# Cross-attention layer on eight cores: seven of 28 softmax tiles scaled by ScalarE, and a new order of work on four engines

## The chip, the cores and the metric

The kernel runs on all 8 cores of one Trainium2 chip. The batch of 32 is split into four entries a core; the cores don't talk to each other. The time is the device time in microseconds of the slowest core.

## The reference, cut to what matters

Two cross-attention stages over the same context `ctx` (32 x 1500 x 128), applied to `x` (32 x 56 x 256). In the kernel the first is "layer 0", the second "layer 1".

```python
# layer 0
p = ctx @ W_mem.T                                   # 256 wide
attn = softmax(x @ p.T / sqrt(256))
c = attn @ p
gate = sigmoid(concat(x, c) @ W_gate.T + b_gate)
x = rmsnorm(x + gate * c) * norm_w
# layer 1: 16 heads of 64
q = layernorm(x) @ Wq / 8
k, v = split(ctx @ Wkv)
sim = where(mask, q @ k.T, -3.4e38)                 # mask True: key takes part
x = x + tanh(attn_gate) * (softmax(sim) @ v) @ Wo
x = x + tanh(ff_gate) * gelu(layernorm(x) @ W1) @ W2
```

The mask of layer 1 is True only in the last quarter of the keys at most (it marks the padded keys), so that the usual path scores the last 375 keys of an entry alone.

## The kernel before, in words

**Tiling.** A core's four entries form two halves `h` of two entries. Layer 0 is done per half, in three chunks `c` of 500 keys: scores (`scores0`, line 1288), maxima (`maxima0`, line 801), exponentials (`exp0`, line 456), transposes (`probs0_T`, line 1295), contexts (`contexts0`, line 1316), the gate (`gate_rows`, line 1328, `gate_bias`, lines 1333 and 1334, `gate_z`, line 1346, `gate_m`, line 1349), then on VectorE `gated`, `fused`, `scaled`, `spread`, `variance` (line 895) and `hat` (line 900, the rows less their mean, times a power computed by GpSimd's `row_scale`, line 362). `rows1` (line 1353) transposes these rows on TensorE, `rows_in` (line 905 on VectorE for one half of the columns, line 507 on ScalarE for the other) takes them out of PSUM, and `queries1` (line 1368) and `absorb` (line 1382) make the queries, already multiplied by the key weights. Layer 0 of half 0 gates layer 1 of half 0 in this way, and so for half 1, whose contexts are computed in between tiles of half 0.

**Layer 1** runs over 28 tiles `n`: entry `b = n // 7`, each of 128 (head, query) rows by 375 keys. A tile goes through TensorE `score_tile` (three matmuls, lines 1396 to 1398: values are split into a high and a low part that TensorE multiplies at its fast rate), VectorE `masked` (line 926, adds the mask and takes the extreme), ScalarE `exp_tile` (line 531, with row sums), VectorE `reciprocals` (line 932, two tiles at a time) and `normalise` (line 937, the tile times its reciprocals, in place), TensorE `probs_T` (line 1409, three transposes), ScalarE `probs_hi` (line 540, the high part) and VectorE `probs_lo` (line 943, the low part). Groups of two or three tiles are then multiplied with the context by `attend` (lines 1424 to 1426) and taken out by ScalarE `outputs_in` (line 545). After the tiles of a half come `values` (line 1440), `values_in` and `values_lo` (lines 551 and 948), `attention_out` (lines 1454 to 1456), `residual` (line 962), GpSimd's `stats2` (line 370), `hat2` (line 972), `rows2` (line 1353 again), `hidden` (line 1471), the GELU and `feed_forward_out` (lines 1483 to 1485). The high and low parts of the weights are made on the way: `output_hi`/`output_lo` (lines 570 and 955), `second_hi`/`second_lo` (lines 577 and 984). GpSimd makes the low parts of the context, `context_lo` (line 329) and `values_lo` (line 337), the mask bias (line 342) and zeroes pads (`value_pads`, line 352, `hidden_pads`, lines 347 and 348).

**What sets the order.** Each engine has a queue written out by hand: lists of such calls in a `fast()` function and ahead of it. An engine runs its list strictly in order, and each call first waits on semaphores that other engines count up. PSUM banks and a ring of 8 probability tiles bound how far an engine can run ahead: `probs_T(n)` waits for `probs_lo(n - 3)`, `masked(n)` for `probs_T(n - 8)`, `score_tile(n)` for `masked(n - 2)`. All loads stand on SP's queue; three of them wait, the one of `w2` for `context_lo(1)`. The wait that the change rewrites is in `probs_T`:

```python
pe.wait_ge(v_prob, n + 1)
```

## Time and profile before

| | |
|---|---|
| median of three runs | 114.12 us |
| the three runs | 113.27 to 114.34 us |
| the profiled execution | 113.24 us |
| its span, slowest core (core 7) | 111.4 us |
| spans of the eight cores | 110.2 to 111.4 us |
| TensorE (PE) busy | 105.2 us, 94% |
| its weight loads (PEld) | 94.0 us |
| VectorE (DVE) busy | 78.5 us, 70% |
| ScalarE (ACT) busy | 66.3 us, 60% |
| GpSimd (POOL) busy | 20.7 us, 19% |
| granted TensorE clock | 1.00 on every core |

The profile is of one execution, on its slowest core. Its own time, 113.24 us, is 1.84 us above its span: what lies ahead of the first and behind the last instruction. Times in rows are microseconds from the start of the span unless ns is said. L with a number is a line of the kernel before.

### The profile page before, as it was taken

The numbers are of one execution on the slowest core, as the hardware profiler recorded it, in microseconds if no ns is written. First come the engines' busy times: TensorE is split into PE (matmuls) and PEld (weight loads), VectorE is DVE, ScalarE is ACT, GpSimd is POOL, SyncE is SP. The second block draws the span as 40 slices with busy tenths as digits, with TensorE's granted clock in tenths as the row PEclk, the third lists the DMA queues.
The fourth block names the chain that finished last, engine by engine and source line by source line (L and its number), as shares of the span: only waits on it lengthen the run. The fifth ranks groups of instructions, "written<-read, shape, count | busy, mean of one in ns | idle before, by whom it ended". The sixth has DMA issues, their size and how long they took to land.

```text
span 111.4 us, 2446 instructions; the slowest of 8 cores (110.2 to 111.4 us)
## 1 busy us (share of the span) xinstructions
PE 105.2 (94%) x854; PEld 94.0 (84%) x854; DVE 78.5 (70%) x217; ACT 66.3 (60%) x167; POOL 20.7 (19%) x35
## 2 busy tenths in 40 slices
PE   6999999977999999999999999999999989999980
PEld 6975788425998888999999899899999969999970
DVE  0355876484139989999999699999997668751420
ACT  5004762205877779596996679979596376245400
POOL 6000060051998000029700000000000040300000
PEclk9999999999999999999999999999999999999999
DMA  3989999999715503700007300000000000000011
GB/s 58 295 275 300 326 304 311 334 336 358 260 56 156 221 6 91 291 0 0 0 0 250 132 0 0 3 6 0 0 3 0 6 0 0 0 3 6 3 53 53
DMA packets 3338, 12.52 MB, mean 112 GB/s; under 512 B 373, under 2 KB 762, under 8 KB 2938
## 3 DMA queue, kind: packets, MB, share of 16 engines
q1 hardware_dynamic: 3322, 12.32, 34.4%
q8 instruction: 8, 0.13, 0.6%
q14 instruction: 8, 0.07, 0.2%
HBM read 12.06 MB, written 0.26 MB: 111 GB/s over the span
## 4 chain that ended last, share of the span: by engine, by line
PE 92%; DVE 3%; issue 1%; POOL 1%; ACT 0%; DVEq 0%; ACTq 0%
PE ps L1409 9%; PE ps L1368 7%; PE ps L1471 6%; PE ps L1396 5%; PE ps L1288 5%; PE ps L1316 5%; PE ps L1424 4%; PE ps L1398 4%; PE ps L1397 4%; PE ps L1425 4%; PE ps L1426 4%; PE ps L1246 4%; PE ps L1382 4%; PE ps L1295 3%; PE ps L1276 2%; PE ps L1454 2%
## 5 line engine op out<-in xcount | busy, mean ns | idle before, releaser
L531 ACT ACTIVATE ctxT<-ctxT,cmin 128x375 f32<-128x375 f32 x28 | 16.9, 606 | 1.8 <-DVE cmin L926 1.8
L943 DVE TENSOR_TENSOR pT_lo<-ps,pT_hi 125x384 fp32r<-125x384 f32 x28 | 14.4, 548 | 1.7 <-ACT pT_hi L540 1.5
L926 DVE CUSTOM_DVE_ANT_0 ctxT<-ps,mbias 128x375 f32<-128x375 f32 x28 | 14.6, 542 | 1.3 <-issue 0.8
L540 ACT ACTIVATE pT_hi<-ps 125x384 fp32r<-125x384 f32 x28 | 12.5, 488 | 2.4 <-PE ps L1409 1.6
L1409 PE MATMUL ps<-ident,ctxT 128*125 128x128 f32 x84 | 12.0, 274 | 0.0
L1424 PE MATMUL ps<-pT_hi,cn_hi 125*128 125x256 f32 (+1 forms) x36 | 11.6, 321 | 0.1
L1409 PEld LDWEIGHTS ps<-ident,ctxT 128*125 128x125 f32 x84 | 11.2, 187 | 0.2
L1425 PE MATMUL ps<-pT_lo,cn_hi 125*128 125x256 f32 (+1 forms) x36 | 10.8, 300 | 0.0
L1426 PE MATMUL ps<-pT_hi,cn_lo 125*128 125x256 f32 (+1 forms) x36 | 10.8, 300 | 0.0
L937 DVE TENSOR_SCALAR ctxT<-ctxT,rsum 128x375 f32<-128x375 f32 x28 | 10.4, 408 | 0.2
L1396 PE MATMUL ps<-cT_hi,q_hi 128*128 128x376 f32 x28 | 10.4, 372 | 0.0
L1398 PE MATMUL ps<-cT_hi,q_lo 128*128 128x376 f32 x28 | 9.4, 334 | 0.0
L1397 PE MATMUL ps<-cT_lo,q_hi 128*128 128x376 f32 x28 | 9.3, 334 | 0.0
L370 POOL TENSOR_TENSOR small<-small,neg_half 128x1 f32<-128x1 f32 x2 | 1.5, 740 | 40.3 <-DVE small L967 40.3
L545 ACT ACTIVATE oT<-ps 128x256 f32<-128x256 f32 (+1 forms) x12 | 5.0, 419 | 5.4 <-PE ps L1426 5.2
L1368 PE MATMUL ps<-lnT,wq 128*128 128x112 f32 x64 | 7.5, 276 | 0.7 <-ACT lnT L507 0.7
L1368 PEld LDWEIGHTS ps<-lnT,wq 128*128 128x128 f32 x64 | 7.4, 192 | 0.9 <-issue 0.9
L1471 PE MATMUL ps<-ffT,wq 128*128 128x112 f32 x64 | 7.6, 274 | 0.0
L1471 PEld LDWEIGHTS ps<-ffT,wq 128*128 128x128 f32 x64 | 7.4, 192 | 0.0
L456 ACT ACTIVATE p<-ps,m 128x500 f32<-128x500 f32 x3 | 2.0, 679 | 8.6 <-DVE m L801 8.6
L1424 PEld LDWEIGHTS ps<-pT_hi,cn_hi 125*128 125x128 f32 x36 | 6.8, 189 | 0.4 <-issue 0.2
L1288 PE MATMUL ps<-ctxT,q0T 128*64 128x500 f32 x24 | 6.4, 606 | 0.6 <-issue 0.6
(152 smaller groups left out, 250.0 us busy)
## 6 DMA issues: line engine op xcount, KB each, us to landing
ctxT<-in_ctxt SPq DMA_DIRECT2D x6, 500.0 KB, 9.5
ctx<-in_ctx SPq DMA_DIRECT2D x2, 768.0 KB, 20.1
wq<-in_wq SPq DMA_DIRECT2D x2, 512.0 KB, 16.7
ctxT<-in_w SPq DMA_DIRECT2D x1, 1024.0 KB, 7.0
wo<-in_wo SPq DMA_DIRECT2D x1, 1024.0 KB, 5.9
wq<-in_w SPq DMA_DIRECT2D x1, 1024.0 KB, 6.0
ctx<-in_nat SPq DMA_DIRECT2D x1, 512.0 KB, 9.8
wkT<-in_wkt SPq DMA_DIRECT2D x1, 512.0 KB, 17.9
```

The lines of the kernel that those rows point to most:

```text
L531: nc.scalar.activation(v, v, ACT.Exp, bias=cmin[:, n:n + 1], scale=-1.0, accum_out=sums[:, n:n + 1]).then_inc(a_exp, 1)
L926: v.tensor_tensor_reduce(out=sc[:, n % RING, :], in0=ps[:, SB[n % 2], ODD:ODD + CH], in1=mbias[:, b, :], scale=-1.0, scalar=-NEG, op0=ALU. ...
L943: v.tensor_tensor(pT_lo[0:KP, u % 2, :, cols], transposed(n), pT_hi[0:KP, u % 2, :, cols].bitcast(fp32), ALU.subtract).then_inc(v_pT, 1)
L1368: ins = mm(ps[:, QB[h][k], i * T:(i + 1) * T], wq[:, k, t, i * 128:(i + 1) * 128], lnT[:, t, :], start=(t == 0), stop=(t == DT - 1))
L1396: mm(bank, q_hi[:, b, cols], cT_hi[:, b, :], start=True, stop=False)
L1397: mm(bank, q_hi[:, b, cols], cT_lo[:, b, :], start=False, stop=False)
L1398: mm(bank, q_lo[:, b, cols], cT_hi[:, b, :], start=False, stop=True).then_inc(pe_s, 1)
L1409: ins = tr(ps[0:KP, TBANK + n % TB, t * 128:(t + 1) * 128], sc[:, n % RING, t * KP:(t + 1) * KP], ident[:, :])
L1424: mm(ps[:, OB, 0:w], cn_hi[0:KP, b, t, :], hi, start=(t == 0), stop=False)
L1425: mm(ps[:, OB, 0:w], cn_hi[0:KP, b, t, :], lo, start=False, stop=False)
L1426: ins = mm(ps[:, OB, 0:w], cn_lo[0:KP, b, t, :], hi, start=False, stop=(t == KT - 1))
L1471: ins = mm(ps[:, W1B[h][k], i * T:(i + 1) * T], w1[:, t, f * 128:(f + 1) * 128], ffT[:, t, :], start=(t == 0), stop=(t == DT - 1))
```

## The change

Seven tiles (3, 7, 11, 17, 20, 23 and 25) lose their `normalise` on VectorE and get one on ScalarE, which does the same multiplication as a copy with a scale; `probs_T` waits on the count of the engine that scaled its tile. `context_lo(0)` gets a wait on the scaling of layer 0's softmax weights. The four lists are rearranged. The arithmetic, the tiles, the loads and the instruction count are the same. In the diff a line of "..." marks what is left out; the long lists are cut to what the prediction speaks of.

```diff
+    ACT_NORMS = (3, 7, 11, 17, 20, 23, 25)
...
# GpSimd: context_lo
                 pool.wait_ge(a_cT, h + 1)
+                if h == 0:
+                    pool.wait_ge(v_v3, 1)
...
# GpSimd: the list
+            values_lo(0)
             context_lo(0)
             stats(0)
-            norm_scale(0)
             row_scale(0)
             mask_bias(0)
             mask_bias(1)
+            mask_bias(2)
+            norm_scale(0)
             context_lo(1)
-            values_lo(0)
-            mask_bias(2)
...
                 norm_scale(1)
+                value_pads(pe_s, TILES)
                 stats2(0)
-                value_pads(pe_s, TILES)
+                stats2(1)
                 hidden_pads(pe_o, len(GROUPS))
-                stats2(1)
...
# ScalarE: new
+            def normalise(n):
+                act.wait_ge(v_rs, n // 2 + 1)
+                nc.scalar.activation(sc[:, n % RING, :], sc[:, n % RING, :], ACT.Copy,
+                                     scale=rsum[:, n:n + 1]).then_inc(a_prob, 1)
...
# ScalarE: start of fast()
-                values_hi(1)
                 exp_tile(0)
                 exp_tile(1)
                 exp_tile(2)
                 exp_tile(3)
-                second_hi(0)
-                second_hi(1)
+                exp_tile(4)
+                exp_tile(5)
                 probs_hi(0)
                 probs_hi(1)
-                exp_tile(4)
-                exp_tile(5)
+                probs_hi(2)
+                values_hi(1)
+                normalise(3)
                 exp_tile(6)
-                probs_hi(2)
+                gate(1)
+                probs_hi(3)
                 exp_tile(7)
...
# ScalarE: end of the attention
                 outputs_in(10)
                 outputs_in(11)
                 values_in(1, 0)
-                rms(1)
-                second_hi(3)
                 values_in(1, 1)
                 rows2_in(0)
+                rms(1)
...
# ScalarE: ahead of fast()
             exp0(0, 0)
+            context_hi(0)
             context_in(0, 0)
+            context_in(1, 0)
             exp0(0, 1)
-            context_in(1, 0)
-            context_hi(0)
...
+            gate_rows_in()
             rows_in(0)
-            context_hi(1)
-            gate_rows_in()
             exp0(1, 0)
+            queries_in(0, 0)
             exp0(1, 1)
-            queries_in(0, 0)
             exp0(1, 2)
             queries_in(0, 1)
             queries_hi(0, 0, 0)
             queries_hi(0, 0, 1)
             queries_hi(0, 1, 0)
             queries_hi(0, 1, 1)
+            context_hi(1)
             probs0_in(1, 1)
...
# VectorE: end of the attention
                 residual(0)
+                second_lo(0)
                 hat2(0)
                 values_lo(1, 0)
                 values_lo(1, 1)
+                second_lo(1)
                 rows2_in(0)
-                second_lo(0)
-                second_lo(1)
                 second_lo(2)
+                second_lo(3)
                 residual(1)
-                second_lo(3)
                 hat2(1)
...
# VectorE: ahead of fast()
             variance(0)
+            hat(0)
             maxima0(1, 0)
-            hat(0)
+            rows_in(0)
             maxima0(1, 1)
-            rows_in(0)
             maxima0(1, 2)
...
# TensorE: probs_T
-                pe.wait_ge(v_prob, n + 1)
+                if n in ACT_NORMS:
+                    pe.wait_ge(a_prob, ACT_NORMS.index(n) + 1)
+                else:
+                    pe.wait_ge(v_prob, n + 1 - sum(m < n for m in ACT_NORMS))
...
# TensorE: ahead of fast()
             gate_m(0)
+            gate_rows(1)
             scores0(1, 0)
-            gate_rows(1)
             scores0(1, 1)
-            scores0(1, 2)
             gate_bias(1)
             rows1(0)
+            scores0(1, 2)
             queries1(0, 0, 0)
...
# TensorE: the tiles, as an example of the moves there
-                score_tile(8)
+                gate_z(1)
+                gate_m(1)
                 probs_T(3)
-                gate_z(1)
                 probs_T(4)
-                gate_m(1)
                 attend(0)
                 probs_T(5)
+                score_tile(8)
+                score_tile(9)
                 probs_T(6)
                 attend(1)
```

Over the rest of the attention the lists of TensorE, VectorE and ScalarE are rearranged in the same small steps: a `masked`, `exp_tile`, `probs_lo` or `score_tile` goes a place or a few up or down, `output_lo(0)` goes from behind `masked(11)` to behind `normalise(10)`, and `hidden(1, 1, 1)` one place ahead of `feed_forward_out(0, 1)`. In the new list each `normalise` of ScalarE stands close behind the `exp_tile` or `probs_hi` calls of the tiles just ahead of it: `normalise(20)` behind `probs_hi(18)`, for instance.

## Rows read from the trace of the kernel before

**Rows 1.** The page's part 1: busy time of each engine, its share, instructions.

```profile
PE 105.2 (94%) x854; PEld 94.0 (84%) x854; DVE 78.5 (70%) x217; ACT 66.3 (60%) x167; POOL 20.7 (19%) x35
```

**Rows 2.** Who TensorE waited for, whole span: us in total, times, longest.

```profile
PE ps L1368 <- ACT lnT L507: 0.7, 1, 0.7
PE ps L1288 <- issue: 0.6, 1, 0.6
PE ps L1454 <- issue: 0.2, 1, 0.2
PE ps L1353 <- DVE ya L972: 0.2, 1, 0.2
```

**Rows 3.** Busy time by stretch: the sum over 34 to 88 us.

```profile
sum 54.00, PE 53.92 PEld 51.03 DVE 50.11 ACT 43.13 POOL 7.07; mean PE 13.48 PEld 12.76 DVE 12.53 ACT 10.78 POOL 1.77
```

**Rows 4.** The chain that ended last, 20 to 27 us: start, length, what.

```profile
20.83 0.99 PE ps L1288 x4
21.82 1.06 PE ps L1328 x4
...
25.49 0.32 PE ps L1333
...
25.93 0.23 PE ps L1353 x2
```

**Rows 5.** The timeline, 23 to 27 us, all engines: start, length, engine, line.

```profile
23.07 0.21 DVE L895 TENSOR_SCALAR small<-mv,small 128x1 f32<-128x1 f32 x1
23.07 0.56 POOL L366 TENSOR_TENSOR small<-small,neg_half 128x1 f32<-128x1 f32 x1
...
23.58 0.56 POOL L362 TENSOR_TENSOR small<-small,neg_half 128x1 f32<-128x1 f32 x1
24.25 0.41 DVE L900 TENSOR_SCALAR ya<-x,mv,small 128x256 f32<-128x256 f32 x1 [0.39 <-POOL small L362]
...
26.18 0.39 DVE L905 TENSOR_SCALAR lnT<-ps,rows 128x112 f32<-128x112 f32 x1 [0.94 <-PE ps L1353]
```

**Rows 6.** The page's part 6: the loads of wq, KB each, us to landing.

```profile
wq<-in_wq SPq DMA_DIRECT2D x2, 512.0 KB, 16.7
```

**Rows 7.** The timeline, 87 to 92 us: the end of half 0.

```profile
89.64 0.55 POOL L370 TENSOR_TENSOR small<-small,neg_half 128x1 f32<-128x1 f32 x1 [34.73 <-DVE small L967]
90.14 0.31 POOL L352 MEMSET v_parts<- 128x256 f32 x1
90.26 0.55 ACT L551 ACTIVATE v_parts<-ps 128x448 fp32r<-128x448 f32 x1 [0.48 <-PE ps L1440]
90.30 0.80 DVE L972 TENSOR_SCALAR ya<-x,mv,small 128x256 f32<-128x256 f32 x1 [0.73 <-POOL small L370]
...
91.02 0.60 DVE L948 TENSOR_TENSOR v_parts<-ps,v_parts 128x448 fp32r<-128x448 f32 x1
```

**Rows 8.** Line 972 alone, hat2: ns min/median/max of one, starts.

```profile
L972 DVE TENSOR_SCALAR ya<-x,mv,small x2: 412/604/796, 90.3 to 97.5; 128x256 f32<-128x256 f32 x2
```

**Rows 9.** Groups of instructions by line and shape: busy us, mean ns.

```profile
L937 DVE TENSOR_SCALAR ctxT<-ctxT,rsum 128x375 f32<-128x375 f32 x28 | 10.4, 408 | 0.2
...
L577 ACT ACTIVATE w_hi<-ctxT 128x512 fp32r<-128x512 f32 x4 | 2.4, 630 | 0.7 <-DMA ctxT<-in_w 0.7
...
L501 ACT ACTIVATE x<-x,small 128x256 f32<-128x256 f32 x2 | 1.0, 498 | 0.0
```

**Rows 10.** Line 955 alone, output_lo: ns min/median/max of one, starts.

```profile
L955 DVE TENSOR_TENSOR wo_lo<-wo,wo_hi x4: 676/683/2011, 52.5 to 75.8; 128x512 fp32r<-128x512 f32 x4
```

**Rows 11.** The timeline, 77 to 79 us: two tiles scaled, then transposed.

```profile
77.42 0.73 DVE L937 TENSOR_SCALAR ctxT<-ctxT,rsum 128x375 f32<-128x375 f32 x2
...
78.36 0.49 PE L1409 MATMUL ps<-ident,ctxT 128*125 128x128 f32 x3
```

**Rows 12.** Groups of instructions by line: GpSimd's two low parts.

```profile
L337 POOL TENSOR_TENSOR cn_lo<-ctx,cn_hi 125x768 fp32r<-125x768 f32 x2 | 3.7, 1850 | 0.1
L329 POOL TENSOR_TENSOR cT_lo<-ctxT,cT_hi 128x752 fp32r<-128x752 f32 x2 | 3.6, 1784 | 11.3 <-ACT cT_hi L432 11.2
```

More of the change, by code:

```diff
@@ L719, in fast @@
                 probs_hi(26)
+                second_hi(3)
                 probs_hi(27)
@@ L1056, in fast @@
             def fast():
+                masked(0)
                 queries_lo(0, 1, 1)
-                masked(0)
                 masked(1)
@@ L1065, in fast @@
                 normalise(1)
+                masked(4)
+                masked(5)
                 reciprocals(1)
                 normalise(2)
-                normalise(3)
-                masked(4)
-                masked(5)
-                probs_lo(0)
-                probs_lo(1)
                 contexts0_in()
-                masked(6)
-                masked(7)
                 reciprocals(2)
-                contexts0_T_in(1)
                 normalise(4)
                 normalise(5)
+                contexts0_T_in(1)
+                probs_lo(0)
+                masked(6)
+                probs_lo(1)
+                gate_sum()
                 probs_lo(2)
-                gate_sum()
+                masked(7)
+                gated(1)
+                probs_lo(3)
                 reciprocals(3)
-                probs_lo(3)
+                fused(1)
+                normalise(6)
+                scaled(1)
                 probs_lo(4)
-                gated(1)
-                normalise(6)
-                fused(1)
+                spread(1)
                 masked(8)
-                scaled(1)
+                variance(1)
                 probs_lo(5)
                 probs_lo(6)
-                spread(1)
-                variance(1)
+                hat(1)
                 masked(9)
-                normalise(7)
-                hat(1)
                 masked(10)
+                rows_in(1)
+                reciprocals(4)
                 masked(11)
-                rows_in(1)
-                output_lo(0)
-                reciprocals(4)
+                probs_lo(7)
                 masked(12)
-                masked(13)
+                reciprocals(5)
                 normalise(8)
                 normalise(9)
-                reciprocals(5)
-                probs_lo(7)
+                masked(13)
                 normalise(10)
-                normalise(11)
+                output_lo(0)
+                output_lo(1)
                 reciprocals(6)
                 normalise(12)
-                normalise(13)
                 probs_lo(8)
@@ L1173, in fast @@
                 normalise(27)
+                probs_lo(24)
                 probs_lo(25)
@@ L1610, in fast @@
                 probs_T(15)
+                probs_T(16)
                 score_tile(21)
```

157 lines of the change are left out of this document (78 added, 79 removed).

## Prediction

> **What bounds the kernel now.** I read the busy times first: TensorE is busy 105.2 of 111.4 us [rows 1], so the change can only pay for itself in TensorE's idle time, 6.2 us. The list of what TensorE waited for splits it [rows 2]: 0.7 us for ScalarE's share of the transposed rows (line 507, then `queries1`), 0.6 us ahead of the last `scores0(1, 2)`, 0.2 us for `hat2(0)` and 0.2 us at the first `attention_out(1, 0)`. These four make 1.7 us. The rest lies ahead of the first matmul and behind the last, where the change touches nothing, but for some tenths at 15 to 20 us. Third, the stretches: from 34 to 88 us TensorE is busy 53.92 of 54 us, VectorE 50.11 and ScalarE 43.13 [rows 3]. VectorE is nearly as full as TensorE, yet nothing waits for it there. So taking seven scalings off VectorE removes no wait: inside the attention there is nothing to win but slack. What the change can win lies before it (23 to 27 us) and behind it (90 to 92 us), and both are matters of order.
>
> **Part 1, ahead of the attention.** Before, TensorE runs `scores0(1, 0)`, `gate_rows(1)`, `scores0(1, 1)`, waits, then `scores0(1, 2)`, `gate_bias(1)`, `rows1(0)`, waits for the rows to be taken out, and starts `queries1` at 26.83. The change puts `scores0(1, 2)` behind `rows1(0)`: the same matmuls fill both waits. Step by step:
> - TensorE's work up to `rows1(0)` is 1.06 + 2 x 0.99 + 0.32 = 3.36 us [rows 4] from 20.83, that is 24.19.
> - `rows1(0)` needs `hat(0)`. Now `variance` ends at 23.28, but GpSimd first runs `norm_scale(0)` (line 366) and starts `row_scale(0)` only at 23.58; `hat(0)` then starts at 24.25 [rows 5]. Moved behind the masks, `norm_scale(0)` no longer stands there: `row_scale(0)` can start at about 23.33, 0.25 us earlier, and `hat(0)`, now ahead of `maxima0(1, 0)`, runs 24.00 to 24.41. TensorE waits 0.27 us for it and runs `rows1(0)` 24.46 to 24.69.
> - `scores0(1, 2)` then takes 0.99 us, to 25.7. Its load has landed: the one before started at 24.43, straight out of the wait.
> - Meanwhile VectorE has `maxima0(1, 0)` (0.67 us by the row of its kind) 24.41 to 25.1 and takes out its half of the rows, 0.39 us [rows 5], to 25.5; ScalarE has `gate_rows_in` first and is done by about 25.2. Neither is late.
> - `queries1` starts at 25.75 in place of 26.83: 1.08 us. Its weights `wq` are loaded by then: issued at 7.0 and 8.3, 16.7 us to landing [rows 6], 23.1 to 23.7 for the first part and about 25 to 25.6 for the second, which is wanted two microseconds later.
> Here TensorE's 0.56 + 0.69 us of waits become 0.27 us, and a matmul behind no wait starts with its weights loaded.
>
> What is late next? `absorb` wants `queries_in`, and ScalarE loses `context_hi(1)` (0.82 us) from in front of it; by hand it is ready 0.4 us early. `context_lo(1)` and with it the load of `w2` come some 3 us later, but `second_hi(0)`, which reads `w2`, moves from 39.6 to about 48 us. No other load moves past another on SP's queue. `values_lo(0)` moves to the front of GpSimd's list, where it waits for ScalarE (17.3 us); the new wait of `context_lo(0)` is met at 16.2 us, costs nothing, and behind it are queued `context_lo(0)` and `stats(0)`.
>
> **Part 2, the end of half 0.** `hat2(0)` takes 0.80 us while GpSimd zeroes pads right beside it (three memsets from 90.14) [rows 7]; its twin for half 1, with GpSimd idle, takes 0.41 [rows 8]. The change moves the value pads ahead of `stats2(0)` and the hidden pads behind `stats2(1)`. `second_lo(0)` (0.68 us) goes ahead of `hat2(0)`, into the time in which GpSimd computes the power (89.64 to 90.19), and ends at about 90.25. So `hat2(0)` runs 90.25 to 90.66 in place of 90.30 to 91.10. `values_lo(1, 0)` (0.60 us) starts at 90.8, when ScalarE's part is out, not at 91.02, and ends at 91.4. TensorE is through with `values` at 90.98: `rows2(0)` runs at once, 0.23 us as the same pair did without a wait [rows 4], where it took 0.44 behind one, and then `attention_out(1, 0)` at about 91.4 in place of 91.83: 0.43 us. `values_lo(1, 1)` is earlier too, as ScalarE's `rms(1)` and `second_hi(3)` have left from in front. Behind `stats2(1)` the pads now lie beside `hat2(1)`; that costs it 0.4 us, but the power ahead of it took 0.93 us beside `second_lo(3)`, which has moved away, and 0.55 otherwise. That cancels.
>
> **Part 3, seven scalings change engine.** One took VectorE 408 ns, 0.37 us from start to start: 2.6 us less in all. On ScalarE no row shows it. The two nearest are copies within SBUF: 630 ns for 512 columns, 498 ns for 256 with a scale by a column [rows 9]; these are the bounds, and between them 375 columns give 560 ns, about 0.46 us from start to start. Seven are 3.2 to 3.9 us. `output_lo(0)` adds to VectorE's relief: it took 2.01 us beside GpSimd's `values_lo(1)`, a twin without company 0.68 [rows 10], and it moves off that place. From 34 to 88 us VectorE falls from 50.1 to some 46.2 us, ScalarE rises from 43.1 to 46.7, both under 54. The totals fit; the order decides. I went along the new lists by hand with the durations of the rows: each `probs_T` finds its tile scaled 0.3 us or more early, as it did before (tiles 20 and 21 were scaled from 77.42 on, 0.37 us each, and tile 20 was transposed at 78.36, half a microsecond after [rows 11]), and each `attend` its low parts. The tightest places are `attend(0)` and `attend(2)`, with 0.2 to 0.5 us. I allow 0.1 us for new waits; the bounds are a gain of 0.1 (the few hundredths idle here) and a loss of 7 x 0.56 = 3.9 us, if nothing hides them.
>
> **Sum.** 1.08 + 0.43 - 0.1 = 1.4 us, 1.2% of the profiled execution: 113.24 - 1.4 = 111.8 us. The median of the runs shown lies 0.9 us above that execution; the same saving from there gives 114.12 - 1.4 = 112.7 us.
>
> **The rivals.**
> *GpSimd's low parts meet the gate's chain.* `values_lo(0)` (1.85 us) and `context_lo(0)` (1.78) [rows 12] now run one after the other from 17.3 to about 20.9. VectorE's `fused` and `scaled`, two inputs from SBUF each, run from 21.47, on the way to `hat(0)`. If GpSimd is 0.6 us later, they meet, and a meeting doubled or tripled such operations [rows 8, 10]: 2 x 0.42 us more ahead of `hat(0)`. The head then gains 0.25 us: total 0.6, 113.5 us. For it: the meeting is real where it happened. Against it: GpSimd's own operation kept its 1.85 us through one. The Trainium skill ("GPSIMD Engine Reference", Specifications) says that GpSimd's SBUF interfaces are shared with VectorE and that they contend with VectorE's instructions in a two-port mode or with two SBUF inputs. By that rule the trace agrees: 0.80 against 0.41, 2.01 against 0.68; were the two low parts on the chain the sum would be this rival's, and my times keep them 0.6 us off it.
> *A new wait within the attention.* The lists are in strict order; a `probs_hi` behind an `exp_tile` whose `masked` is late holds back three tiles of PSUM. Two or three waits of 0.3 us leave 0.6 us of gain: 113.5 us. For it: ScalarE goes from 80% to 86% busy here. Against it: VectorE ran at 93% without one.
> *ScalarE becomes the bound (slower).* Place: its seven scalings, 36 to 82 us. Each stands ahead of a `probs_hi` that TensorE's next `attend` waits for. If all seven push TensorE by their 0.56 us, that is 3.9 us, less 1.5 won: 2.4 us slower, 116.5 us. It decides from the point where 2.7 of the seven do. Against it: ScalarE had 10.9 us of idle time in these 54 and most of its waits were for TensorE.
> *All waits go.* The wait for `hat(0)` too, and the tenths between 15 and 20 us: 2.0 us, 112.1 us.
>
> **How the numbers follow.** My forecast 0.52 (112.7, its own range 112.2 to 113.3); low parts on the chain 0.08 and a new wait within 0.18 (both 113.5); ScalarE as the bound 0.07 (116.5); all waits go 0.15 (112.1). The shown runs of one kernel spread over 1.07 us, so 1%, 1.14 us, is about what a measurement tells from no change. Faster by over 1% (under 112.98): four fifths of the forecast, all of the last case, and some of the middle ones, 0.62. Slower by over 1%: 0.05. The rest, 0.33. The range 111.8 to 113.9 leaves out the slower case and the ends of the others.
>
> **What would show it.** Right: `queries1` of half 0 starts near 25.8, with no wait for line 507; `hat2(0)` takes 0.41 us and `attention_out(1, 0)` follows `rows2(0)` with no gap; TensorE is busy all through 34 to 87 us; VectorE's busy time is down by some 4 us, ScalarE's up by 3.9, and a scaling there takes some 0.56 us. Wrong: TensorE waits for `oT`, `pT_hi` or a scaled tile in the attention, `fused` or `scaled` takes 0.8 us, or `hat(0)` ends later than 24.7.

## The result, and the profile after

The changed kernel takes 112.69 us (median of 20 runs, 112.16 to 113.38), the kernel before 113.62 beside it on the same chip (20 runs). The ratio is 0.9924, with an interval of 0.9904 to 0.9943: 0.76% faster, some 0.86 us. The prediction had the sign and the range right, and the saving too large: 1.4 us forecast. The result lies in the class "within 1%", to which it had given 0.33, not in the likeliest. That it also named 112.7 us as the new time is luck: it took 1.4 us from a median of three runs, 114.12, and over 20 runs the kernel before has 113.62. The chip has a slower state that some executions fall into; the ratios here leave those out, the medians of the experiments do not.

The busy times of the changed kernel, against [rows 1]:

```profile
PE 104.7 (95%) x854; PEld 93.5 (84%) x854; DVE 75.5 (68%) x210; ACT 69.3 (63%) x174; POOL 20.4 (18%) x35
```

VectorE gave up 3.0 us and ScalarE took 3.0. What TensorE waited for, on the slowest core, against [rows 2] (us in total, times, longest):

```profile
PE ps L1277 <- DMA pack<-in_gate_w: 0.8, 1, 0.8
PE ps L1465 <- issue: 0.3, 1, 0.3
PE ps L1361 <- DVE ya L987: 0.2, 1, 0.2
PE ps L1361 <- DVE ya L915: 0.2, 1, 0.2
```

The 0.7 us for `rows_in` and the 0.6 us ahead of `scores0(1, 2)` are gone, as forecast, and what is left there is 0.2 us for `hat(0)` (line 915), forecast too. The 0.8 us at the top is a wait for the load of the gate's weights, at 15 us; it is what makes this core the slowest of the execution. "issue" means that the trace shows nothing that would explain the wait. At the end of half 0 nothing is gone: the wait for `hat2(0)` (line 987) stays, and the one at `attention_out(1, 0)` (line 1465) is no shorter. The stretch of [rows 3], half a microsecond earlier, on core 3:

```profile
33.50:87.50 54.00, 54.00 (x447) 51.23 (x447) 47.56 (x144) 47.26 (x127) 6.94 (x8) 1.00 0.20 60
```

The columns are the stretch, its length, then the busy time of TensorE, its weight loads, VectorE, ScalarE and GpSimd, the granted clock, and the share and rate of the DMA engines. The granted clock is 1.00, the upper of its two levels, and no core of either profiled execution is below 0.996 in the mean. TensorE is busy for all of it, as it was before, so "busy" doesn't tell whether this stretch became shorter. So I measured from start to start: on each core the time between the first matmuls of named steps, and then the median over the eight cores. The seven stages are, in us:

| from, to | before | after |
|---|---|---|
| `gate_z(0)` to `queries1` of half 0 | 6.75 | 6.16 |
| `queries1` of half 0 to `score_tile(0)` | 7.03 | 7.05 |
| `score_tile(0)` to `queries1` of half 1 | 18.97 | 18.36 |
| to `values(0, 0)` | 17.41 | 18.04 |
| to `values(1, 0)` | 18.82 | 18.51 |
| to `hidden(0, ...)` | 5.51 | 5.53 |
| to the end of the last matmul | 13.39 | 13.39 |

One `score_tile` and one `probs_T` stand on the other side of a border after the change, so the three stages of the attention are read as a sum: 55.20 before, 54.91 after. The saving is 0.59 us in the head, 0.29 in the attention, nothing at the end of half 0 (5.51 to 5.53), and in all 0.84 us, which agrees with the 0.86 of the timed runs. The prediction had 1.08, -0.1 and 0.43.

What lies ahead of `gate_z(0)` is not in the table. From the first `contexts0` to `gate_z(0)` takes 6.43 us on every core before and on six of the eight after (6.65 and 7.48 on the other two, the 7.48 being the core with the 0.8 us wait above), so the change gains nothing there. Where that stretch begins differs from core to core: `gate_z(0)` starts anywhere between 19.14 and 20.42 us in the one execution and between 19.57 and 20.46 in the other. One execution of each kernel can't tell whether the change moves that.

**The head differs by core.** TensorE's timeline of the kernel before, core 7 (the core on which the prediction was worked out):

```profile
19.70 0.70 PE L1346 MATMUL ps<-wz,c0T 128*128 128x256 f32 x2
...
24.43 1.06 PE L1288 MATMUL ps<-ctxT,q0T 128*64 128x500 f32 x4 [0.56 <-issue]
...
26.83 1.90 PE L1368 MATMUL ps<-lnT,wq 128*128 128x112 f32 x15 [0.69 <-ACT lnT L507]
```

and core 1 of the same execution:

```profile
20.39 0.70 PE L1346 MATMUL ps<-wz,c0T 128*128 128x256 f32 x2 [0.15 <-DVE c0T L859]
...
23.50 1.90 PE L1288 MATMUL ps<-ctxT,q0T 128*64 128x500 f32 x8
...
26.74 2.01 PE L1368 MATMUL ps<-lnT,wq 128*128 128x112 f32 x16 [0.69 <-ACT lnT L507]
```

From `gate_z` to `queries1` core 7 takes 7.13 us and core 1 takes 6.35. The difference is the wait ahead of the last `scores0`, which core 1 doesn't have. That wait is for a load: by the trace's semaphore events the last part of the context's third tile of half 1 landed at 24.34 on core 7, just ahead of the matmul at 24.43, and at 23.05 on core 1, long before it was wanted. Three cores are like core 1 (6.35), the other five take 6.71 to 7.13. The changed kernel, core 7:

```profile
20.25 0.70 PE L1354 MATMUL ps<-wz,c0T 128*128 128x256 f32 x2
...
25.05 0.44 PE L1361 MATMUL ps<-ident,ya 128*128 128x128 f32 x2 [0.17 <-DVE ya L915]
25.42 1.06 PE L1296 MATMUL ps<-ctxT,q0T 128*64 128x500 f32 x4
26.41 0.81 PE L1376 MATMUL ps<-lnT,wq 128*128 128x112 f32 x5
```

6.16 us here, and 6.15 to 6.17 on every core. So the change saves 0.97 us on core 7, 0.59 on the median core and 0.19 where the load was in time.

**The end of half 0.** The changed kernel's timeline, core 3, against [rows 7]:

```profile
88.82 0.68 DVE L999 TENSOR_TENSOR rest_r<-ctxT,w_hi 128x512 fp32r<-128x512 f32 x1
88.99 0.94 POOL L373 TENSOR_TENSOR small<-small,neg_half 128x1 f32<-128x1 f32 x1 [9.08 <-DVE small L982]
...
90.03 0.41 DVE L987 TENSOR_SCALAR ya<-x,mv,small 128x256 f32<-128x256 f32 x1 [0.53 <-POOL small L373]
...
90.50 0.44 PE L1361 MATMUL ps<-ident,ya 128*128 128x128 f32 x2 [0.19 <-DVE ya L987]
...
91.19 0.35 PE L1465 MATMUL ps<-wo_hi,v_parts 128*128 128x256 f32 x1 [0.25 <-issue]
```

`hat2(0)` takes 0.41 us in place of 0.80, as forecast. But the power ahead of it takes 0.94 in place of 0.55: `second_lo(0)` (line 999) lies beside it now. What one operation won, the one before it lost.

### The profile page after: what moved, and what is told of

The parts are those of the page before. It is cut to its first block, busy times and chain, and to the rows that moved or that the text cites. A ratio compares the mean times of both kernels' runs of the same rounds, so it can differ in the third digit from the quotient of the medians.

```text
span 110.8 us, 2447 instructions; the slowest of 8 cores (109.8 to 110.8 us)
## 1 busy us (share of the span) xinstructions
PE 104.7 (95%) x854; PEld 93.5 (84%) x854; DVE 75.5 (68%) x210; ACT 69.3 (63%) x174; POOL 20.4 (18%) x35
## 4 chain that ended last, share of the span: by engine, by line
PE 76%; DMA 10%; DVE 5%; SPq 2%; issue 1%; POOL 1%; DVEq 0%
DMA pack<-in_gate_w 10%; PE ps L1420 9%; PE ps L1376 7%; PE ps L1482 6%; PE ps L1404 5%; PE ps L1324 4%; PE ps L1435 4%; PE ps L1405 4%; PE ps L1406 4%; PE ps L1436 4%; PE ps L1437 4%; PE ps L1390 4%; SPq L261 2%; PE ps L1465 2%; PE ps L1494 2%; PE ps L1303 2%
## 5 line engine op out<-in xcount | busy, mean ns | idle before, releaser
L941 DVE CUSTOM_DVE_ANT_0 ctxT<-ps,mbias 128x375 f32<-128x375 f32 x28 | 15.1, 544 | 2.0 <-issue 1.1
L952 DVE TENSOR_SCALAR ctxT<-ctxT,rsum 128x375 f32<-128x375 f32 x21 | 8.3, 412 | 0.2
L1436 PEld LDWEIGHTS ps<-pT_lo,cn_hi 125*128 125x128 f32 x36 | 6.8, 189 | 0.0
L1437 PEld LDWEIGHTS ps<-pT_hi,cn_lo 125*128 125x128 f32 x36 | 6.8, 188 | 0.0
```

Source lines behind the costliest of these rows:

```text
L941: v.tensor_tensor_reduce(out=sc[:, n % RING, :], in0=ps[:, SB[n % 2], ODD:ODD + CH], in1=mbias[:, b, :], scale=-1.0, scalar=-NEG, op0=ALU. ...
L1436: mm(ps[:, OB, 0:w], cn_hi[0:KP, b, t, :], lo, start=False, stop=False)
L1437: ins = mm(ps[:, OB, 0:w], cn_lo[0:KP, b, t, :], hi, start=False, stop=(t == KT - 1))
```

## The experiments

All ratios are to the kernel before, with 95% intervals; stages are medians over the eight cores, as in the table above. A stage that nothing touched repeats to some 0.03 us from kernel to kernel. The exception is the one from `values(1, 0)` to `hidden`: on some cores the matmuls of `attention_out` follow each other every 0.113 us and not every 0.118, and such a core reads 5.42 where the others read 5.52. In most kernels the median lies with the others; in experiment 6 it reads 5.43. A ratio is known to 0.2 to 0.4%: where a part is worth less than 0.4 us the stage decides, not the ratio.

### 1. `second_lo(0)` away from the power

```diff
 # VectorE
-                second_lo(0)
                 hat2(0)
                 values_lo(1, 0)
                 values_lo(1, 1)
+                second_lo(0)
                 second_lo(1)
```

> The changed kernel with second_lo(0) moved from ahead of hat2(0) to behind values_lo(1, 1). Theory: the tail of half 0 won nothing because second_lo(0), with two inputs from SBUF, ran beside GpSimd's power and made it take 0.94 us in place of 0.55; then the power is 0.55 again, hat2(0) 0.41, the two waits of TensorE there (0.2 and 0.3 us) go, and the time is 0.4 us under the changed kernel's: ratio to before about 0.989. Rival: what holds attention_out(1, 0) is ScalarE's values_in(1, 0) and values_lo(1, 0) alone: hat2(0) comes 0.4 us earlier, rows2(0) too, but attention_out(1, 0) starts where it did, and the ratio stays 0.992.

112.25 us, ratio 0.991 (0.9872 to 0.9949); the stage from `values(1, 0)` to `hidden` takes 5.35 us, 0.18 less than the changed kernel's. The timeline of this kernel:

```profile
89.02 0.56 POOL L373 TENSOR_TENSOR small<-small,neg_half 128x1 f32<-128x1 f32 x1 [9.08 <-DVE small L982]
89.63 0.55 ACT L559 ACTIVATE v_parts<-ps 128x448 fp32r<-128x448 f32 x1 [0.48 <-PE ps L1451]
89.69 0.41 DVE L987 TENSOR_SCALAR ya<-x,mv,small 128x256 f32<-128x256 f32 x1 [0.75 <-POOL small L373]
90.21 1.39 DVE L963 TENSOR_TENSOR v_parts<-ps,v_parts 128x448 fp32r<-128x448 f32 x2
...
91.04 0.35 PE L1465 MATMUL ps<-wo_hi,v_parts 128*128 128x256 f32 x1 [0.33 <-issue]
```

The power is back at 0.56, `hat2(0)` stays at 0.41, and `rows2(0)` (at 90.28, not shown) waits for nothing. So the loss was the meeting with `second_lo(0)`. All eight cores take 5.35 us, so the gain is not one of the matmuls' pace. Only half of the recovered 0.4 us reaches the end: `attention_out(1, 0)` still waits 0.33 us. Ahead of it lies a second chain that has nothing to do with the norm: ScalarE's half of the values starts at 89.63, VectorE's `values_lo(1, 0)` 0.58 us later, and the matmul 0.83 us after that.

### 2. The value pads beside `hat2(0)` again

Experiment 1 with the pads back where they were:

```diff
 # GpSimd
-                value_pads(pe_s, TILES)
                 stats2(0)
-                stats2(1)
+                value_pads(pe_s, TILES)
                 hidden_pads(pe_o, len(GROUPS))
+                stats2(1)
```

> As t1, with GpSimd's pads back in their old place, between stats2(0) and stats2(1), beside hat2(0). Theory: hat2(0) takes 0.80 us again in place of 0.41, rows2(0) starts 0.2 us later with a wait and attention_out(1, 0) 0.2 us later: from values(1, 0) to hidden 5.5 us in place of 5.35. Rival: the pads cost nothing on the path, since attention_out(1, 0) waits for ScalarE's values_in(1, 0) and not for hat2(0): 5.35 us.

A single run, 112.89 us. The stage takes 5.52 us (5.42 on three cores), 0.17 more than in experiment 1:

```profile
90.00 0.31 POOL L355 MEMSET v_parts<- 128x256 f32 x1
...
90.16 0.80 DVE L987 TENSOR_SCALAR ya<-x,mv,small 128x256 f32<-128x256 f32 x1 [0.74 <-POOL small L373]
90.25 0.31 POOL L350 MEMSET h_hi<- 128x256 f32 x1
90.50 0.31 POOL L351 MEMSET h_lo<- 128x256 f32 x1
```

`hat2(0)` takes 0.80 again. With experiment 1 this closes the account of the end of half 0: moving the pads is worth 0.17 us, and putting `second_lo(0)` beside the power costs 0.18, so the change's two edits cancel.

### 3. The other chain at the end of half 0

Experiment 1, and `values(1, 0)` one place earlier on TensorE, its evacuation ahead of that of group 11, the last group of tiles:

```diff
 # ScalarE
-                outputs_in(11)
                 values_in(1, 0)
+                outputs_in(11)
...
 # TensorE
-                attend(11)
                 values(1, 0)
+                attend(11)
                 values(1, 1)
```

> As t1, and values(1, 0) goes ahead of attend(11) on TensorE, values_in(1, 0) ahead of outputs_in(11) on ScalarE. Theory: in t1 attention_out(1, 0) still waited 0.33 us, for values(1, 0), values_in(1, 0) and values_lo(1, 0) one after the other; with values(1, 0) a microsecond earlier nothing holds it: from values(1, 0) and attend(11) on, TensorE has no wait before hidden, the end of TensorE's work comes 0.35 to 0.5 us earlier than in t1, ratio about 0.986. Rival: something else holds attention_out(1, 0), VectorE's hat2(0) or the pads, and the wait stays: ratio 0.990.

112.6 us, ratio 0.9941 (0.9909 to 0.9973). The wait at `attention_out(1, 0)` is gone, and another has come, in the list of TensorE's waits:

```profile
PE ps L1451 <- ACT oT L553: 0.6, 1, 0.6
```

`values(1, 1)` wants the output of group 11, which ScalarE now takes out right before it: 0.6 us. Neither the theory nor the rival of this run had that wait. The last three stages (17.28, 6.90, 13.59) add up to 0.53 us more than in experiment 1. The end of half 0 has no room for this order.

### 4. The head alone

```diff
 # the kernel before, GpSimd
-            norm_scale(0)
             row_scale(0)
             mask_bias(0)
             mask_bias(1)
+            norm_scale(0)
...
 # ScalarE
+            gate_rows_in()
             rows_in(0)
             context_hi(1)
-            gate_rows_in()
...
 # VectorE
-            maxima0(1, 0)
             hat(0)
-            maxima0(1, 1)
+            maxima0(1, 0)
             rows_in(0)
+            maxima0(1, 1)
...
 # TensorE
-            scores0(1, 0)
             gate_rows(1)
+            scores0(1, 0)
             scores0(1, 1)
-            scores0(1, 2)
             gate_bias(1)
             rows1(0)
+            scores0(1, 2)
```

> The kernel before with the change of the head alone: norm_scale(0) behind the masks 0 and 1, hat(0) ahead of maxima0(1, 0), rows_in(0) ahead of maxima0(1, 1), gate_rows_in ahead of rows_in(0), gate_rows(1) first and scores0(1, 2) behind rows1(0) on TensorE. Theory: from gate_z(0) to queries1 6.2 us in place of 6.4 to 7.1 (median 6.75) on the eight cores, time 0.6 us less than before, ratio 0.995. Rival: the gain of the head is given back within the attention, where VectorE is nearly full: the stage gains 0.6 and the time nothing, ratio 0.999 to 1.001.

113.1 us, ratio 0.9965 (0.9925 to 1.0005): by the ratio alone hardly told from nothing. The stage tells: 6.16 us, the changed kernel's value on the median core, with the end of half 0 at 5.52. The head's 0.59 us come from these moves and from nothing else.

But the rival of this run is right on half of the cores. The attention takes 55.29 us in the median (before 55.20), and 55.41, 55.55, 55.80 and 57.02 on four of the eight. On these four, and only there, ScalarE waits 0.75 us or more for the load of `w2`, since in the old order `second_hi(0)` stands ahead of `probs_hi(0)`. Core 4, the slowest:

```profile
40.09 1.16 ACT L577 ACTIVATE w_hi<-ctxT 128x512 fp32r<-128x512 f32 x2 [2.38 <-DMA ctxT<-in_w]
```

Before the change this wait was 0.69 us at most, and what hung on it cost TensorE next to nothing (55.36 us on that core). In the new order `second_hi(0)` comes at 48.5 us or later and doesn't wait, and all cores take 54.88 to 54.93. So a head that is through earlier needs the later `second_hi(0)` beside it, or the load takes part of the gain back.

### 5 and 6. Two of the head's edits, one at a time

The changed kernel with `scores0(1, 2)` back ahead of `gate_bias(1)`:

```diff
             scores0(1, 1)
+            scores0(1, 2)
             gate_bias(1)
             rows1(0)
-            scores0(1, 2)
```

> The changed kernel with scores0(1, 2) back in front of gate_bias(1) and rows1(0), where it stood before. Theory: that one move won what the head gained: from gate_z(0) to queries1 of half 0 takes 6.16 us in the changed kernel and then 6.7 to 6.8 (the 0.69 us wait for the rows comes back, the 0.17 us wait for hat(0) goes), and the time is 0.5 to 0.6 us more, ratio about 0.997. Rival: the earlier hat(0) and GpSimd's norm_scale(0) out of the way won it: 6.2 to 6.3 us, ratio 0.993.

113.08 us, ratio 0.9975 (0.9943 to 1.0007). The stage takes 6.37 or 6.38 us on five cores, but 6.45, 6.73 and 7.02 on the three on which the load of the context was later. That is less than the 6.7 to 6.8 of the theory on most cores and more than the rival's 6.2 to 6.3. And the changed kernel with only `norm_scale(0)` back ahead of `row_scale(0)`:

```diff
             stats(0)
+            norm_scale(0)
             row_scale(0)
             mask_bias(0)
             mask_bias(1)
             mask_bias(2)
-            norm_scale(0)
```

> The changed kernel with GpSimd's norm_scale(0) back between stats(0) and row_scale(0). Theory: row_scale(0) starts 0.25 us later, hat(0) is on TensorE's path to queries1, and the wait for it grows from 0.17 to about 0.4 us: from gate_z(0) to queries1 6.4 us in place of 6.16. Rival: TensorE's matmuls set that stage and hat(0) has slack: 6.16 to 6.2 us.

112.68 us, ratio 0.9949 (0.9924 to 0.9973), stage 6.37 us. So either edit without the other leaves 6.37, what the kernel before has where its load is in time (6.35), and both together give 6.16: the norm has to be early and the matmuls have to stand behind it. (`hat(0)`, `rows_in(0)` and `gate_rows_in` keep their new places in both; no run took these back.) What moving `scores0(1, 2)` gives beyond that is cover for a late load, up to 0.8 us on a core on which it is late. The cover has an end: in the profiled execution of experiment 11, whose head is the changed kernel's, the load came later still on one core, and that core takes 6.87 us.

### 7. Half a `scores0` in the last wait

`rows1(0)` still waits 0.17 us for `hat(0)`. The changed kernel with `scores0(1, 2)` split, one of its two column halves ahead of `rows1(0)`, one behind:

```diff
-            def scores0(h, c):
+            def scores0(h, c, js=range(J)):
...
-                for j in range(J):
+                for j in js:
...
             gate_bias(1)
+            scores0(1, 2, [0])
             rows1(0)
-            scores0(1, 2)
+            scores0(1, 2, [1])
```

> The changed kernel with the last scores0(1, 2) cut: its first two matmuls ahead of rows1(0), its last two behind. Theory: the head is a chain of VectorE and GpSimd up to hat(0) and then the taking out of the rows, with 0.99 us of matmuls to lay beside two gaps; half of them fill the 0.17 us wait for hat(0) and the cold weight load behind it, and the other half nearly covers the 0.55 us in which the rows are taken out: from gate_z(0) to queries1 5.9 to 6.0 us in place of 6.16. Rival: the second gap needs all of it, and 0.2 to 0.3 us of wait for lnT comes in place of the wait for hat(0): 6.15 to 6.25 us.

113.01 us, ratio 0.9981 (0.9953 to 1.0008), stage 6.89: 0.73 us worse, where the theory had a gain and the rival next to no change. (Two cores take 7.44 and 8.49 us, as their load of the context came late; the median isn't touched by them.) The chain that ended last, core 0:

```profile
24.32 0.98 PE ps L1296 x2
25.30 0.37 PE ps L1362 x2
25.67 0.98 PE ps L1296 x2
```

Each half takes 0.98 us by itself, where both together had taken 0.99 [rows 4]. Split, they cost twice. This experiment failed as a mending, and what it showed stands in the last section.

### 8. GpSimd's low part on the gate's chain

The rival that the prediction priced at 0.85 us, made to happen: GpSimd runs one more operation, the subtraction of `context_lo(0)` itself (752 elements a row), ahead of it, so that it is done twice:

```diff
 # the changed kernel, GpSimd
             values_lo(0)
+            context_lo_ahead()
             context_lo(0)
             stats(0)
```

> The changed kernel with context_lo(0)'s operation done twice, so that GpSimd is busy 1.8 us longer, over the time of fused(0), scaled(0) and the statistics. It prices the rival of the prediction that GpSimd's low parts meet the gate's chain. Theory: scaled(0) and fused(0), two inputs from SBUF each, take about 0.8 us in place of 0.42, stats(0) comes later by a few tenths, and from gate_z(0) to queries1 it takes 6.8 to 7.2 us in place of 6.16. Rival: VectorE's operations keep their 0.42 us and only GpSimd's stats(0) comes late: 6.3 to 6.6 us.

A single run, 114.07 us; stage 7.31, 1.15 us more than the changed kernel's. The timeline, core 5:

```profile
22.22 1.78 POOL L332 TENSOR_TENSOR cT_lo<-ctxT,cT_hi 128x752 fp32r<-128x752 f32 x1
...
22.70 1.59 DVE L897 SCALAR_TENSOR_TENSOR ya<-ya,rows 128x256 f32<-128x256 f32 x1
```

`fused(0)` takes 1.59 us in place of 0.42, and GpSimd's operation beside it its usual 1.78. The theory of this run had 0.8 us for it and for `scaled(0)`, that is a factor of two. There is no such factor: `fused(0)` ends 0.29 us after GpSimd's operation has ended (24.00), and `scaled(0)`, which comes behind, takes its usual 0.42. A meeting that began otherwise bears this out, `output_lo(0)` in the kernel before, core 7:

```profile
52.09 1.85 POOL L337 TENSOR_TENSOR cn_lo<-ctx,cn_hi 125x768 fp32r<-125x768 f32 x1
...
52.48 2.01 DVE L955 TENSOR_TENSOR wo_lo<-wo,wo_hi 128x512 fp32r<-128x512 f32 x1
```

GpSimd's operation had 1.46 us to go (to 53.94) when this one began, and it took 1.33 longer than its 0.68 alone. `fused(0)` began with 1.30 to go and took 1.17 longer. In the changed kernel the power began with 0.51 of `second_lo(0)` to go and took 0.39 longer. In all three the later operation is longer by what was left of the earlier one, less 0.12 or 0.13 us. The mechanism of this rival is real. In the changed kernel it doesn't happen, as GpSimd was through with both low parts at 21.68 and `fused(0)` began at 22.23.

### 9. The seven scalings back on VectorE, in the new order

```diff
-    ACT_NORMS = (3, 7, 11, 17, 20, 23, 25)
+    ACT_NORMS = ()
...
 # VectorE, and so for 7, 11, 17, 20, 23, 25
                 normalise(2)
+                normalise(3)
```

> The changed kernel with the seven scalings back on VectorE, each directly behind its neighbour's, all else in the new order. Theory: they lay beside TensorE's work on either engine; VectorE is some 2.6 us fuller between 34 and 88 us and TensorE still waits for nothing: the same as the changed kernel within 0.2 us, ratio 0.992 to 0.994. Rival: the 0.3 us that the changed kernel won between the first score tile and values(1, 0) came from VectorE's relief: that goes and more, TensorE waits for scaled tiles or low parts, 0.5 to 1.5 us more, ratio 0.997 to 1.005.

113.1 us, ratio 0.996 (0.9931 to 0.9989). The attention's three stages are 18.64, 18.06 and 18.85, in all 55.55 us: 0.64 more than the changed kernel, 0.35 more than the kernel before. The timeline, first this kernel, core 0:

```profile
82.92 0.74 DVE L945 TENSOR_SCALAR ctxT<-ctxT,rsum 128x375 f32<-128x375 f32 x2
...
83.58 1.01 DVE L951 TENSOR_TENSOR pT_lo<-ps,pT_hi 125x384 fp32r<-125x384 f32 x2
...
83.77 1.07 PE L1420 MATMUL ps<-ident,ctxT 128*125 128x128 f32 x6
...
84.59 0.36 PE L1465 MATMUL ps<-wo_hi,v_parts 128*128 128x256 f32 x1
```

and the changed kernel, core 0:

```profile
83.23 0.82 PE L1420 MATMUL ps<-ident,ctxT 128*125 128x128 f32 x6
83.80 0.36 PE L1465 MATMUL ps<-wo_hi,v_parts 128*128 128x256 f32 x1
```

The same six transposes, but the next matmul starts 0.82 us after the first of them, not 0.57. That is a wait of 0.25 us, and not for the scaling itself: both tiles are scaled by 83.66, before the transposes begin. `probs_T(27)` also waits for `probs_lo(24)`, the first of the two low parts at 83.58, which ends at 84.13; its first transpose starts at 84.28, where 84.10 was due. The two scalings of this pair stand ahead of that low part in VectorE's list here as in the changed kernel, but VectorE, with seven more, comes to them later. The list of waits doesn't have it and the busy time doesn't fall: a matmul's record reaches beyond the start of the next one, and the wait lies under it.

### 10. The seven scalings on ScalarE, in the old order

```diff
 # the kernel before
+    ACT_NORMS = (3, 7, 11, 17, 20, 23, 25)
...
 # ScalarE, and so for 7, 11, 17, 20, 23, 25
                 probs_hi(1)
+                normalise(3)
...
 # VectorE, and so for the others
-                normalise(3)
```

The wait of TensorE's `probs_T` is changed as in the change itself.

> The kernel before in its old order with the seven scalings alone moved to ScalarE's list, behind the exponentials and high parts that stand there. Theory: in the old order the short waits of the attention (0.32 and 0.21 us in front of attend(1) and attend(3)) come from where things stand in the lists, not from how full VectorE is: stages and time the same as before within 0.2 us, ratio 0.998 to 1.002. Rival: VectorE's relief alone shortens them, 0.3 to 0.5 us less between the first score tile and values(1, 0), ratio 0.996.

115.04 us, ratio 1.009 (1.0055 to 1.0124): slower. The three stages are 19.31, 17.59 and 19.48, in all 56.38 us, 1.18 more than before. Neither the theory nor the rival had this. The timeline, this kernel, core 7:

```profile
50.11 0.39 ACT L551 ACTIVATE oT<-ps 128x256 f32<-128x256 f32 x1
50.19 0.34 PE L1404 MATMUL ps<-cT_hi,q_lo 128*128 128x376 f32 x1
...
50.65 0.36 PE L1433 MATMUL ps<-pT_hi,cn_hi 125*128 125x256 f32 x1
```

and the same place in the kernel before, core 7:

```profile
49.65 0.34 PE L1398 MATMUL ps<-cT_hi,q_lo 128*128 128x376 f32 x1
49.82 0.28 PE L1424 MATMUL ps<-pT_hi,cn_hi 125*128 125x256 f32 x1
```

0.46 us from start to start here, 0.17 there. This `attend` waits 0.29 us for `outputs_in` of the group before, which empties the PSUM bank that it writes: ScalarE is through with that at 50.50, since `normalise(7)` now stands ahead of it. (The low parts of its tiles were done at 49.49.) TensorE's order is the same in both kernels, so they can be compared matmul by matmul: on core 7 this kernel falls back by some 0.37 us here, by 0.30 at `absorb` (0.2 of it in the list of waits, for `queries_in`), by 0.20 at the transposes and the `attend` near 78.5 of the kernel before, and by 0.40 at those near 82. So the loss lies in four places. Where a scaling stands in the old list was a choice of this experiment, and others could cost less. With experiment 9 the attention's four cases are, in us:

| | old order | new order |
|---|---|---|
| all scalings on VectorE | 55.20 (before) | 55.55 (experiment 9) |
| seven on ScalarE | 56.38 (experiment 10) | 54.91 (after) |

The scalings alone make the attention longer, and so does the new order alone; together they save 0.29 us.

### 11. Fourteen scalings on ScalarE

Tiles 5, 9, 13, 15, 19, 21 and 27 as well, each close behind ScalarE's steps of the tiles ahead of it:

```diff
-    ACT_NORMS = (3, 7, 11, 17, 20, 23, 25)
+    ACT_NORMS = (3, 5, 7, 9, 11, 13, 15, 17, 19, 20, 21, 23, 25, 27)
```

> The changed kernel with seven more scalings (tiles 5, 9, 13, 15, 19, 21, 27) on ScalarE: 14 of 28. ScalarE gets some 3.3 us more between 34 and 88 us, about 50 of 54. Theory (TensorE waits for whichever of the two engines is fuller): several short waits in front of probs_T and attend, 0.5 to 2 us in all, ratio 0.997 to 1.01. Rival: the total does not matter as long as it stays under TensorE's: within 0.2 us of the changed kernel, ratio 0.992 to 0.994.

113.77 us, ratio 1.0045 (1.0019 to 1.0071). The three stages add up to 56.23 us, 1.32 more than the changed kernel. A stretch of 55 us of it, core 1, and of TensorE's waits the one that is new:

```profile
33.50:88.50 55.00, 54.52 (x446) 51.15 (x444) 46.26 (x137) 50.11 (x134) 7.28 (x9) 1.00 0.16 59
```

```profile
PE ps L1390 <- ACT qT L524: 0.4, 1, 0.4
```

ScalarE is busy 50.11 of 55 us and VectorE 46.26: the roles are exchanged, and ScalarE's part of the queries is late by 0.4 us. This is the prediction's rival "ScalarE becomes the bound", at fourteen tiles. At seven, in the new order, TensorE has no wait for ScalarE in its list.

### 12. One more try inside the attention

Experiment 1, and `probs_lo(2)` one place up on VectorE, as `attend(0)` still waits for it. The changed kernel, TensorE, core 7:

```profile
43.35 0.92 PE L1420 MATMUL ps<-ident,ctxT 128*125 128x128 f32 x6
44.22 0.41 PE L1435 MATMUL ps<-pT_hi,cn_hi 125*128 125x384 f32 x1
```

```diff
 # VectorE
-                gate_sum()
                 probs_lo(2)
+                gate_sum()
```

> As t1 (second_lo(0) behind values_lo(1, 1)), and on VectorE probs_lo(2) ahead of gate_sum. Theory: attend(0) waits for probs_lo(2), hidden in a step of 0.87 us from the first transpose of probs_T(3) and (4) to attend(0) where the same step takes 0.57 elsewhere; with gate_sum (0.33 us) out of the way that step is 0.6 us and the stage from the first score tile to queries1 of half 1 takes 18.1 us in place of 18.36; with t1's 0.18 us the time is 0.4 us under the changed kernel's, ratio about 0.989. Rival: gate(1), which waits for gate_sum, comes later and holds probs_hi(3) on ScalarE: the stage stays at 18.3 or more, ratio 0.991.

112.69 us, ratio 0.9884 (0.9843 to 0.9926). This kernel, core 2:

```profile
43.68 0.92 PE L1420 MATMUL ps<-ident,ctxT 128*125 128x128 f32 x6
44.35 0.42 PE L1435 MATMUL ps<-pT_hi,cn_hi 125*128 125x384 f32 x1
...
47.37 0.49 PE L1420 MATMUL ps<-ident,ctxT 128*125 128x128 f32 x3
47.84 0.36 PE L1435 MATMUL ps<-pT_hi,cn_hi 125*128 125x256 f32 x1
```

`attend(0)` now follows 0.67 us after the transposes, not 0.87, but `attend(1)` follows 0.47 us after its three, where it follows after 0.25 in the changed kernel. It now waits for `outputs_in(0)` on ScalarE, which ends at 47.70. The rival of this run had said so in the main: `gate(1)` waits for `gate_sum` and starts 0.80 us behind the first of the six transposes, not 0.45, and all that ScalarE has behind it is later. The stage is 18.38 us, no better than 18.36. Its ratio is the best of all, but its own median is that of the changed kernel, and all its stages are those of experiment 1: the ratio owes its size to the kernel before, which ran at 113.98 beside it and at 113.3 beside experiment 1.

So the versions that beat both kernels are experiments 1 and 12, by 0.18 us in the stages; in the timed runs their intervals overlap with that of the changed kernel.

## Why the prediction was right in its sign and too large in its size

**Part 1, the head: right mechanism, mis-sized.** The order of events came as forecast: both waits went, one of 0.17 us for `hat(0)` stayed, `queries1` starts with its weights there, and `absorb` and GpSimd's low parts were late for nothing. The term was 1.08 us, and it measured 0.59. On core 7 it would have been nearly right: the stage was forecast at 6.05 us and takes 6.16, as `rows1(0)` takes 0.37 us behind its wait and not 0.23. But the "from" was read off one core. 0.56 us of it was a wait for a late load, and three of the eight cores of the same execution had no such wait. Experiments 5 and 6 show that without that load the head is worth only 0.2.

**Part 2, the end of half 0: the failed step.** It is the sentence that `second_lo(0)` "goes into the time in which GpSimd computes the power (89.64 to 90.19)". The power kept no such time: it took 0.94 us beside `second_lo(0)` (experiment 1: 0.56 without). The prediction knew this meeting, for it cancelled the same pair in half 1, and didn't see that it was making it in half 0. Forecast 0.43 us, measured nothing. The term was mis-sized as well: with the meeting gone (experiment 1) the stage is 0.16 us shorter than before (5.35 for 5.51), and not 0.43, as `attention_out(1, 0)` hangs on the values' own chain through two engines. The prediction let it start at about 91.4, the moment `values_lo(1, 0)` ends. Its own row has 0.21 us between the two: that operation ended at 91.62 (91.02 and 0.60, [rows 7]) and the matmul started at 91.83. With that in, the term would have been some 0.2 us.

The Trainium skill ("SBUF — State Buffer", Who interferes with whom) says of the interfaces that VectorE and GpSimd share that the one who comes first has them for its whole instruction and the other is blocked, where VectorE has two inputs in SBUF and GpSimd reads SBUF too. The runs agree, in both directions: `fused(0)` came second and ended 0.29 us after GpSimd's low part (experiment 8), and in the changed kernel the power came second and ended 0.43 us after `second_lo(0)` (89.50 to 89.93), which itself kept its 0.68. Read so, a meeting has a price ahead of time: not a factor, but about the rest of the operation that is already running (experiment 8). By the prediction's own times `second_lo(0)` had some 0.6 us to go when the power was to begin, more than the 0.43 that the term was to win.

**Part 3, the attention: wrong reasoning, small error.** "Taking seven scalings off VectorE removes no wait" rested on TensorE's 53.92 busy of 54 us [rows 3]. The waits were there, hidden in "busy". In the kernel before, core 7, TensorE:

```profile
46.76 0.82 PE L1409 MATMUL ps<-ident,ctxT 128*125 128x128 f32 x6
47.65 0.35 PE L1424 MATMUL ps<-pT_hi,cn_hi 125*128 125x256 f32 x1
```

0.89 us where six transposes take 0.57, so 0.3 us of wait. The `attend` behind them waits for ScalarE's `outputs_in(0)`, which empties its PSUM bank at 47.51. The new order puts two `score_tile` between these transposes, and the `attend` follows without a wait. VectorE has no part in this wait; in the new order the seven scalings do matter, by the wait of experiment 9. Forecast was a loss of 0.1 us, measured a gain of 0.29. The table under experiment 10 shows what carries it: 0.64 us from the seven scalings in the new order, less 0.35 for what the new order costs without them. The forecast that the order decides held; that the scalings cost little held only in the new order. How the 0.35 us of the new order is spread over its many moves stays open: no run undid them one by one.

The durations forecast were close: a scaling on ScalarE takes 604 ns in the mean (560 forecast), and `output_lo` at most 0.69 us in place of 2.01. The shift of work was smaller than forecast on VectorE: in the stretch it fell from 50.11 to 47.56 us, with 46.2 forecast, while ScalarE rose from 43.13 to 47.26, with 46.7 forecast. What else VectorE spends there was not followed up.

**The rivals.** The low parts on the gate's chain stayed off it, by 0.55 us where 0.6 was forecast; the price was 1.15 us and not 0.85 (experiment 8). ScalarE as the bound begins between seven and fourteen tiles in the new order, and its mechanism is there at seven in the old one (experiment 10). "All waits go" had two parts, and neither came: the wait for `hat(0)` stays at 0.17 us, and from the first `contexts0` to `gate_z(0)` nothing is gained. "A new wait within the attention" gave the time that came nearest, 113.5 from 114.12, that is 0.6 us saved where 0.86 was measured, but for another reason: the gain that it missed was lost in the head and at the end of half 0, not here.

## What to carry to other kernels

Before a term of the sum is taken from a wait of one core, read the same wait on the others: a wait for a load is different on each. When an operation is moved "into the time" of another engine, ask what the two share: in the three meetings of VectorE and GpSimd measured in experiment 8 the later operation paid for nearly all that was left of the earlier, whichever engine it was on. A wait for a load can also sit behind another one: the old order had room for the load of `w2` only as long as the head was late. And where an engine is shown as all busy, compare start-to-start distances of equal steps before saying that nothing waits, and look up in the kernel all that the late step waits for before naming the cause: here 0.2 to 0.3 us a place was hidden in this way, and an order and a division of work that each cost time alone gained it together.

## What the runs showed of the hardware that was not expected

The two 64-column matmuls of a pair in `scores0` run side by side: their records start 0.01 us apart, a call of four takes 0.99 us, and half a call, two matmuls on the same column half, takes 0.98 (experiment 7). The Trainium skill ("TensorEngine Tiling (Array Packing)", Key Properties) says that tiles of the array work independently and can run matmuls in parallel; experiment 7 agrees, since taking the pairs apart doubled their time. Whoever splits such a call to fill a gap pays for the whole twice.

The blocking between VectorE and GpSimd can cost more than the operation is long: 1.17 us on one of 0.42 (experiment 8). A slowing also reaches an operation with one tensor as its input: `hat2(0)`, 0.41 us alone, takes 0.80 beside three memsets that only write (experiment 2). Whether this is the same blocking, no run separates.
